# W1 threshold sums in another order, and three row tiles split as rows and turned by DMA

**Profile.** One profiled execution on the slowest core, in us unless ns is written; L12 is line 12 of the kernel. 1 busy time (PEld: TensorE's weight loads), 2 busy tenths in 40 slices (PEclk: granted clock), 3 DMA queues, 4 the chain that ended last, 5 costly groups with the idle time before them and its releaser, 6 DMA issues.

```text
span 150.9 us, 1921 instructions; the slowest of 8 cores (147.7 to 150.9 us)
## 1 busy us (share of the span) xinstructions
PE 133.5 (88%) x702; PEld 67.2 (44%) x702; DVE 105.2 (70%) x211; ACT 84.1 (56%) x138; POOL 45.4 (30%) x35
## 2 busy tenths in 40 slices
PE   1007989899999899999999799999999999999993
PEld 1005587344444443344444454444444444444582
DVE  0369898875899984989889978688778848510110
ACT  3003687069999699979990819777766720000000
POOL 4004999999995000000000000000000000699000
PEclk9999999689999999999999999999999999999999
DMA  3999999999999991000000000000000000004712
GB/s 102 233 288 330 335 319 337 313 325 295 300 349 329 319 343 41 0 0 0 0 4 0 0 0 0 2 4 0 0 0 0 0 0 4 0 0 179 269 39 70
DMA packets 5242, 19.35 MB, mean 128 GB/s; under 512 B 593, under 2 KB 849, under 8 KB 4210
## 3 DMA queue, kind: packets, MB, share of 16 engines
q1 hardware_dynamic: 5234, 19.24, 39.2%
HBM read 17.14 MB, written 2.10 MB: 127 GB/s over the span
## 4 chain that ended last, share of the span: by engine, by line
PE 50%; ACT 24%; DVE 16%; DMA 5%; issue 2%; SPq 0%; ACTq 0%; DVEq 0%
PE ph L731 23%; PE po L757 14%; ACT h L364 5%; ACT h_parts L360 5%; DMA consts_xs<-memory_rows 5%; DVE bn L424 5%; ACT w_q L321 4%; ACT w_q L333 3%; ACT above L332 3%; PE po L830 3%; DVE x L458 2%; DVE w_q L505 2%; DVE conv_sum L603 2%; PE ph L744 2%; PE ps L830 2%
## 5 line engine op out<-in xcount | busy, mean ns | idle before, releaser
L731 PE MATMUL ph<-xt_hi,w_q 128*128 128x512 f16 x128 | 49.5, 387 | 0.5 <-DVE w_q L499 0.5
L731 PE MATMUL ph<-xt_lo,w_q 128*128 128x512 f16 x128 | 49.5, 387 | 0.0
L287 POOL TENSOR_SCALAR w_q<-w_raw 128x512 f16<-128x512 f32 x16 | 34.1, 2157 | 11.1 <-DMA w_raw<-w 11.1
L293 POOL TENSOR_TENSOR x<-x,b_all 128x512 f32<-128x512 f32 x8 | 9.8, 1264 | 82.3 <-DVE b_all L669 82.3
L360 ACT ACTIVATE h_parts<-ph,b_s 128x512 f16<-128x512 f32 x32 | 22.7, 708 | 14.6 <-PE ph L731 14.6
L511 DVE TENSOR_TENSOR h_parts<-h,h_parts 128x512 f16<-128x512 f32 x32 | 22.1, 694 | 12.3 <-ACT h L364 12.3
L364 ACT ACTIVATE h<-ph,b_s 128x512 f32<-128x512 f32 x32 | 22.6, 706 | 0.0
L757 PE MATMUL po<-w_q,h_parts 128*128 128x512 f16 x96 | 21.1, 379 | 0.0
L731 PEld LDWEIGHTS ph<-xt_hi,w_q 128*128 128x128 f16 x128 | 12.7, 99 | 16.6 <-issue 2.1
L731 PEld LDWEIGHTS ph<-xt_lo,w_q 128*128 128x128 f16 x128 | 12.7, 99 | 15.3 <-issue 1.1
L703 PE MATMUL ps<-ident 128*128 128x256 f16 x60 | 10.5, 331 | 10.0 <-DVE x L458 9.8
(11 more groups left out here) (75 smaller groups left out, 122.7 us busy)
## 6 DMA issues: line engine op xcount, KB each, us to landing
w_raw<-w SPq DMA_DIRECT2D x4, 1024.0 KB, 20.1
w_raw<-conv_w SPq DMA_DIRECT2D x4, 1024.0 KB, 20.3
w_raw<-w SPq DMA_DIRECT2D x6, 512.0 KB, 13.7
x<-x_rows SPq DMA_DIRECT2D x4, 512.0 KB, 16.6
out_rows<-x SPq DMA_DIRECT2D x7, 256.0 KB, 2.1
consts_xs<-memory_rows SPq DMA_DIRECT2D x3, 512.0 KB, 21.4
w_raw<-w SPq DMA_DIRECT2D x4, 256.0 KB, 16.5
consts_xs<-memory_first_rows SPq DMA_DIRECT2D x1, 544.0 KB, 4.8
```

Of the source, the lines that this page charges most:

```text
L287: nc.gpsimd.tensor_scalar(w1_q[:, c, :], w1_raw[:, c, :], 0.0, SIGN_SIZE, ALU.is_ge, ALU.subtract).then_inc(w1_signs_made, 1)
L731: last = nc.tensor.matmul(z_bank(g, c)[:, :], w1_q[:, c, k * P:(k + 1) * P], part[:, k, :], start=(k == 0 and part is xt_hi), stop=(k == C ...
```

**Old kernel.**

| what | value |
|---|---|
| median time | 151.62 us |
| the profiled execution's own time | 152.71 us |
| its span, slowest core (core 3) | 150.9 us |
| spans of all cores | 147.7 to 150.9 us |
| mean granted TensorE clock, core 3 / core 7 / the other six | 0.988 / 0.989 / 0.998 to 1.000 |
| TensorE / VectorE / ScalarE / GpSimd busy | 133.5 / 105.2 / 84.1 / 45.4 us |
| share of the chain that ended last: TensorE / ScalarE / VectorE | 50% / 24% / 16% |
| first `layer1(0, 0)` multiplication on core 3 | 27.37 us |
| first `layer1(1, 0)` multiplication on core 3 | 92.52 us |
| last W1 part's size read out by ScalarE on core 3 | 25.89 us |
| last two W1 sums on TensorE on core 3 | 26.33 us |

**Computes.**

```python
m = concat([concat([low_memory[:, 19:], conv(old_memory, conv_w) + conv_b]), concat([short_memory[:, 77:], inputs])])
x = x + m                                    # memory = layernorm(x)
gamma = mean(abs(W));  Wq = clip(round(W / (gamma + 1e-5)), -1, 1)
h = relu(layernorm(x) @ Wq1.T + b1)          # 512 -> 2048
x = x + h @ Wq2.T + b2                       # 2048 -> 512
```

**Patch.** The W1 parts are added up by TensorE in the order 0 to 5, 7, 6, 8 in place of 0 to 8, part 6 is summed by ScalarE in place of VectorE, and the unneeded matmuls between the sums (`warm_up`) are counted anew. Group 1's row tiles 0 to 2 are split into two float16 parts as rows, in SBUF, and each part is turned by a DMA transpose on the SyncE queue; only tile 3 is turned by TensorE and split from PSUM as before. VectorE's order changes with it: tiles 0 to 2 get their variances, roots and normalisation ahead of the convolution's sum, and tile 3 gets a root of its own after it.

```diff
@@ -41,7 +41,7 @@
 W1_PARTS = (2, 2, 2, 2, 4, 1, 1, 1, 1)
 THR_UNIT = 0.5 / (NF * D)
 W2_PARTS = (4, 4, 4, 2, 2)
-DVE_PARTS = ((5, 6, 7), (3, 4))
+DVE_PARTS = ((5, 7), (3, 4))
 MM1_BANKS = 4
 MM2_BANKS = 2
 H32_RING = 4
@@ -49,9 +49,11 @@
 SIGN_SIZE = 0.5
 WARM_ROWS = 6
 WARM_TURN = 3
-W1_SUM_WARM = (0, 0, 0, 10, 0, 5, 3, 0, 0)
+W1_SUM_ORDER = (0, 1, 2, 3, 4, 5, 7, 6, 8)
+W1_SUM_WARM = (0, 0, 0, 14, 5, 0, 0, 2, 0)
 W1_FIRST_CUTS = ((0, 1), (1, 2), (2, CD))
 CONV_TURN_AT = 11
+ROW_TILES = 3
 W2_SIDES_AFTER = (13, 15)
 TILE_ORDER = (2, 3, 0, 1)
 WQ_LEAD = 5
@@ -108,6 +110,8 @@
         xs = consts_xs[:, C_ALL:].rearrange("p (g t d) -> p g t d", g=2, t=T)
         xt_hi = sb("xt_hi", [P, CD, G], F16)
         xt_lo = sb("xt_lo", [P, CD, G], F16)
+        row_hi = sb("row_hi", [P, ROW_TILES, D], F16)
+        row_lo = sb("row_lo", [P, ROW_TILES, D], F16)
         h_parts = sb("h_parts", [P, CF, 2, G], F16)
         h_hi, h_lo = h_parts[:, :, 0, :], h_parts[:, :, 1, :]
         h32 = sb("h32", [P, H32_RING, G], F32)
@@ -191,6 +195,9 @@
         x_turned = sem("x_turned")
         xt_hi_ready = sem("xt_hi_ready")
         xt_ready = sem("xt_ready")
+        row_hi_ready = sem("row_hi_ready")
+        row_lo_ready = sem("row_lo_ready")
+        rows_turned = [sem(f"rows_turned{t}") for t in range(ROW_TILES)]
         nmr_ready = sem("nmr_ready")
         x1_moved = sem("x1_moved")
         x1_biased = sem("x1_biased")
@@ -256,6 +263,12 @@
                 sp.dma_start(conv_wt[:, k * RATE:(k + 1) * RATE, :].rearrange("p r d -> p (r d)"), conv_w[k]).then_inc(
                     conv_w_loaded[k], DMA)
 
+            sp.wait_ge(z_ready, CF)
+            for t in range(ROW_TILES):
+                sp.wait_ge(row_hi_ready, t + 1)
+                sp.dma_start_transpose(xt_hi[:, :, t * P:(t + 1) * P], row_hi[:, t, :]).then_inc(rows_turned[t], DMA)
+                sp.wait_ge(row_lo_ready, t + 1)
+                sp.dma_start_transpose(xt_lo[:, :, t * P:(t + 1) * P], row_lo[:, t, :]).then_inc(rows_turned[t], DMA)
             for t in range(T):
                 sp.wait_ge(x1_biased, T + t + 1)
                 sp.dma_start(out[0, t], x1[:, 0, t, :]).then_inc(out_stored, DMA)
@@ -335,11 +348,18 @@
 
             def first_parts(g, t, bank):
 
-                act.wait_ge(x_turned, g * T + t + 1)
-                if g == 1 and t == 0:
+                if g == 0:
+                    act.wait_ge(x_turned, t + 1)
+                else:
+                    act.wait_ge(x_turned, T + 1 + t - ROW_TILES)
                     act.wait_ge(z_ready, CF)
                 nc.scalar.activation(xt_hi[:, :, t * P:(t + 1) * P], bank[:, :].rearrange("p (c g) -> p c g", c=CD),
                                      ACT.Copy).then_inc(xt_hi_ready, 1)
+
+            def row_first_parts(t):
+
+                act.wait_ge(xln_ready, T + t + 1)
+                nc.scalar.activation(row_hi[:, t, :], xs[:, 1, t, :], ACT.Copy).then_inc(row_hi_ready, 1)
 
             def move(g, t):
 
@@ -396,11 +416,14 @@
                 side_w2(c)
                 if c == 5:
                     root(0, T, 2 * T, 3 * T + 1)
-                if c == 13:
-                    root(1, T, 2 * T, 4 * T + 1)
+                if c == 11:
+                    root(1, T, T + ROW_TILES, 3 * T + 1 + ROW_TILES)
+                if 12 <= c < 12 + ROW_TILES:
+                    row_first_parts(c - 12)
                 if 6 <= c < 6 + T:
                     move(0, c - 6)
-            for t in range(T):
+            root(1, T + ROW_TILES, 2 * T, 4 * T + 1)
+            for t in range(ROW_TILES, T):
                 first_parts(1, t, ps[(t + 1) % 2])
             for t in range(T):
                 move(1, t)
@@ -465,9 +488,14 @@
                                         ALU.subtract, ALU.mult).then_inc(xln_ready, 1)
 
             def second_parts(g, t, bank):
-                dve.wait_ge(xt_hi_ready, g * T + t + 1)
+                dve.wait_ge(xt_hi_ready, t + 1 if g == 0 else T + 1 + t - ROW_TILES)
                 nc.vector.tensor_tensor(xt_lo[:, :, t * P:(t + 1) * P], bank[:, :].rearrange("p (c g) -> p c g", c=CD),
                                         xt_hi[:, :, t * P:(t + 1) * P], ALU.subtract).then_inc(xt_ready, 1)
+
+            def row_second_parts(t):
+                dve.wait_ge(row_hi_ready, t + 1)
+                nc.vector.tensor_tensor(row_lo[:, t, :], xs[:, 1, t, :], row_hi[:, t, :], ALU.subtract).then_inc(
+                    row_lo_ready, 1)
 
             def threshold(w):
 
@@ -620,33 +648,35 @@
                 more_w2(1)
 
             added = link(add_memory(1, T - 1))
-            for t in range(T):
-                if t == T - 1:
-                    more_w2(1)
-                    sum_conv()
-                    after(added)
-                    dve.wait_ge(conv_summed, RATE)
-                    comp_rows = x1[COMP_AT:P, 1, T - 1, :]
-                    nc.vector.scalar_tensor_tensor(comp_rows, conv_sum[COMP_AT:P, :],
-                                                   consts[COMP_AT:P, C_COMP:C_COMP + 1], comp_rows, ALU.mult,
-                                                   ALU.add).then_inc(x1_made, 1)
+            for t in range(ROW_TILES):
                 dve.wait_ge(x1_made, T + t + 1)
                 made = stats(1, T + t, x1[:, 1, t, :])
                 if t > 0:
                     variance(1, T + t - 1, last)
                 last = made
-                if t < T - 1:
+                more_w2(1)
+            variance(1, T + ROW_TILES - 1, last)
+            inverse_root(1, T, T + ROW_TILES, 5, SCALE)
+            for t in range(ROW_TILES):
+                normalise(1, t)
+            for t in range(ROW_TILES):
+                row_second_parts(t)
+                if t < 2:
                     more_w2(1)
-            variance(1, 2 * T - 1, last)
+            sum_conv()
+            after(added)
+            dve.wait_ge(conv_summed, RATE)
+            comp_rows = x1[COMP_AT:P, 1, T - 1, :]
+            nc.vector.scalar_tensor_tensor(comp_rows, conv_sum[COMP_AT:P, :], consts[COMP_AT:P, C_COMP:C_COMP + 1],
+                                           comp_rows, ALU.mult, ALU.add).then_inc(x1_made, 1)
+            more_w2(1)
+            dve.wait_ge(x1_made, 2 * T)
+            variance(1, 2 * T - 1, stats(1, 2 * T - 1, x1[:, 1, T - 1, :]))
             memory_means(1)
-            inverse_root(1, T, 2 * T, 5, SCALE)
-            for t in range(T):
-                normalise(1, t)
-                if t == 1:
-                    more_w2(1)
+            inverse_root(1, 2 * T - 1, 2 * T, 6, SCALE)
+            normalise(1, T - 1)
             more_w2(CF)
-            for t in range(T):
-                second_parts(1, t, ps[(t + 1) % 2])
+            second_parts(1, T - 1, ps[T % 2])
             for n, t in enumerate(TILE_ORDER):
                 finish_tile(0, t, n, y0_banks[t])
             for c in range(CF):
@@ -688,8 +718,8 @@
                 else:
                     pe.wait_ge(abs_summed[0], j + 1 - by_dve)
                 last = nc.tensor.matmul(po[0][:, 0:1], thr_units[:, :], wsum[:, 0, j:j + 1], start=False,
-                                        stop=(j == len(W1_PARTS) - 1))
-                if j == len(W1_PARTS) - 1:
+                                        stop=(j == W1_SUM_ORDER[-1]))
+                if j == W1_SUM_ORDER[-1]:
                     last.then_inc(total_ready, 1)
 
             def w2_total():
@@ -718,7 +748,10 @@
                     pe.wait_ge(out_ready, c - 1)
                 if c == 0:
 
-                    pe.wait_ge(xt_ready, (g + 1) * T)
+                    pe.wait_ge(xt_ready, T if g == 0 else T + T - ROW_TILES)
+                    if g == 1:
+                        for t in range(ROW_TILES):
+                            pe.wait_ge(rows_turned[t], 2 * DMA)
                 elif g == 0:
 
                     pe.wait_ge(w1_quant, c)
@@ -771,7 +804,7 @@
             for t in range(T):
                 turn(0, t, ph[t])
                 warm_up(WARM_TURN)
-            for j, count in enumerate(W1_SUM_WARM):
+            for j, count in zip(W1_SUM_ORDER, W1_SUM_WARM):
                 w1_threshold(j)
                 warm_up(count)
             def turn_conv():
@@ -799,15 +832,8 @@
             conv()
             for c in range(CF):
                 layer2_first(c)
-                if c == CF - 4:
-
-                    turn(1, 0, ps[1])
-                    turn(1, 1, ps[0])
                 if c == CF - 2:
-                    for t in range(2, T):
-
-                        pe.wait_ge(xt_ready, T + t - 1)
-                        turn(1, t, ps[(t + 1) % 2])
+                    turn(1, T - 1, ps[T % 2])
             for c in range(CF):
                 layer1(1, c)
             for t in range(T - 1):
```

**After the run.** Change in run time: +0.97%.

The kernel took 152.83 us after the change (median of six runs, 152.47 to 153.75). Its ratio to the kernel before is 1.0097, with an interval of 1.0054 to 1.0139: slower by about 1.5 us.

A forecast was written before the change was run, and what follows sets the result against it. TensorE, VectorE and ScalarE were taken to pace one another, with TensorE waiting on VectorE's longer work. Sum: 151.6 + 1.2 (later layer) - 0.25 (W1 order) + 0.3 (clock) = 152.8 us, range 150.3 to 155.3.

The forecast's parts named there:

- the W1 term: At the end of the W1 sums: the new order shortens it by about 0.25 us.
- the term for the clock: Share for a clock drop at the gap and a dip denser warm-ups may spare: called half a microsecond, summed as 0.3.
- Three turns and a wait of 0.85 us leave TensorE: Before group 1's first layer: TensorE loses three of four turns (about 1.3 us) and the wait, 2.6 us without new waits.
- the best case of 148.8 us: VectorE's work overlaps better than added up and TensorE never waits: 2.6 + 0.25 us less, the strongest way to end faster.
- TensorE idles 2.8 us before step 14: In group 0's second layer: TensorE wants W2 slice 14 at 86.0 us but gets it at 88.8.
- 0.9 us before the turn: After step 14 ends at 90.5 us, TensorE waits about 0.9 us for tile 3 before turning it.
- ScalarE's delay: ScalarE, with three new copies between its sides, delays VectorE's weight slice 14 by about 1 us, from 87.7 to 88.8.
- The three normalisations: In VectorE's work ahead of weight slice 14: three normalisations of 0.5 us each, entered in the sum as 1.4.
- The weight slice pushed behind the convolution: VectorE reaches W2 slice 14 only after the row work and convolution sums, at 87.7 us, 88.8 with ScalarE; TensorE needs it.
- The six DMA transposes have nine us of slack: Issued from about 80.2 to 84.5 us, they have nine us of slack; no profile row prices them.
- A lower clock behind the gap: The 2.8 us gap may drop some core's clock, as at 27.4 us, where slower matmuls cost 2 us.
- what denser matmuls may spare: The denser warm-ups may spare a clock dip; it shares the half microsecond set aside for the clock.

**Why the prediction was right.**

The forecast was 152.8 us, with 150.3 to 155.3 as its range, and 152.83 was measured. That the two agree to 0.03 us is luck: the W1 term was off by 0.14 us, the term for the clock was a guess, and the kernel before itself had medians of 151.62 and 152.06 us in two sets of runs.

The main cause is a longer chain of work on VectorE, which partly waits for ScalarE, up to group 1's last tile. The change splits tiles 0 to 2 as rows. Ahead of tile 3's normalisation this puts three subtractions of 0.6 us, 0.78 us of waits for ScalarE's copies (one wait of 0.50 us for ScalarE before), a second root of 1.3 us with its trip, and one more weight pass of 0.6 us, together about 4.0 us. That normalisation ended 14.33 us after the pass for W2 slice 11 where it had ended 10.25 us after it. Only 2.92 of these 4.08 us came back through the shorter tail on TensorE, so the second group's first layer began 64.33 us after the first group's in place of 63.17. With the three subtractions given to GpSimd the layer began after 62.54 us and the kernel took 150.71 us, where the kernel after took 152.83.

- *Three turns and a wait of 0.85 us leave TensorE, 2.6 us if nothing else waits.* TensorE's turns did fall from 1.9 to 0.6 us, but this was not where the end was set. The two terms named add up to 2.15 us and not to 2.6, and so the best case of 148.8 us was 0.45 us too low by its own terms.
- *TensorE idles 2.8 us before step 14 (of the 16 of the first group's second layer) and 0.9 us before the turn, and the layer starts 1.2 us later.* Measured: 2.66, 0.61 and 1.16 us. ScalarE's delay was put at 1 us and the two waits were 0.78 us. The three normalisations were said to take 0.5 us each and entered as 1.4; they took 1.46 us.
- *The weight slice pushed behind the convolution is what TensorE waits for.* It was, but this is the step that failed as a cause. With slice 14 put ahead of the convolution's sum, step 14 waited no more, and the layer still began 64.35 us after group 0's on the core that kept its clock: the wait moved to tile 3's turn. The sum came out right because it also followed VectorE through to tile 3.
- *The six DMA transposes have nine us of slack.* They had slack, but less. The issues followed one another 1.3 us apart, the last began 5.8 to 7.3 us ahead of the layer, and all had landed at least 1.6 us ahead of it. The Trainium skill, "DMA: Bandwidth & Descriptors", section "Latency and other measured facts", gives 261 GB/s for a DMA transpose with a non-contiguous middle dimension; by it a part of 128 KB would move in an estimated 0.5 us. The trace shows one issue each 1.3 us and 2.5 us to landing, and the trace decides.
- *The W1 order saves 0.25 us.* Mis-sized: 5.70 us became 5.59, which is 0.11. With this part alone the kernel's ratio to the kernel before was 0.9972 (0.9934 to 1.0011).
- *A lower clock behind the gap may cost 2 us; with what denser matmuls may spare, 0.3 us was added.* Both came. The low clock behind the gap was seen on four of eight cores in the profiled run, and cost 0.43 to 0.94 us each, not 2: part of the slower steps fell into the 0.61 us wait before the turn, which none of the four shows. With the gap filled by 20 unneeded matmuls no core showed it there and the ratio fell from 1.0097 to 1.0050, though the intervals of the two overlap. The Trainium skill, "TensorE: Matmul & The Clock Gate", section "What's actually happening", says that the array runs at one of two rates, set by how busy it has lately been; matmuls of 0.22 us before the wait and about 0.43 us behind it agree. The denser matmuls at the W1 sums spared clock: with the W1 part alone 4 of 72 cores had a mean clock under 0.995 in a run, before it 32 of 200.

The parts can be read from kernels that were timed side by side. The W1 part alone gave 0.9972, which is about 0.4 us less, with an interval that takes in no gain. With the row tiles as well, and the clock kept by the unneeded matmuls, the ratio was 1.0050: 1.2 us more, which is the 1.16 us of the stage. What is left up to 1.0097, 0.7 us, is put down to the lower clock of the kernel as it stands. That last part is not certain, because this kernel was timed in another set of runs, where its median was only 0.14 us above the one with the clock kept.

**What to carry to other kernels.**

Taking work off the busiest engine gives nothing if the engine that feeds it gets more to do ahead of the last item it must deliver; count the feeder's time from a common instruction to that last item, before and after. Where a wait sits between two items of one feeder, changing their order only moves the wait, and one wait in one piece may cost clock besides. Work that is free of the late item may go to an idle engine: that gave 1.8 us here. Putting it behind the late item on the same engine was not tried.

**What had not been expected of the hardware.**

- Joining the waits was worse than leaving them apart. With slice 14 ahead of the convolution's sum, seven of eight cores showed a mean clock of 0.75 to 0.91 from 84 to 94 us in place of four cores at 0.83, and the kernel took 154.73 us.
- Equal waits did not have equal effects. In the kernel after, before step 14 of the first group's second layer, waits of 2.67 us cost cores 4, 5 and 7 their full clock, one of 2.26 us cost core 0 the same, and waits of 2.66 to 2.68 us left cores 1, 2, 3 and 6 at full clock. No run shows what decided it.
- A VectorE pass ran longer beside GpSimd. With the subtractions on GpSimd, one weight pass took 1.15 us in place of 0.68. The Trainium skill, "SBUF — State Buffer", section "SBUF: two separate sides", says that a VectorE operation with two SBUF inputs and a GpSimd operation that reads SBUF take turns at a shared pair of ports. The trace of core 1 agrees: the pass began at 79.87 us and ended at 81.02, which is 0.55 us after GpSimd's first subtraction ended at 80.47. That subtraction, with a VectorE pass of 0.68 us beside its start, took 1.78 us; the third, beside no weight pass, took 1.16.
- A DMA transpose of one part (128 x 512 float16) kept SyncE about 1.25 us to issue, now and then up to 2.08, and landed in 2.5 us as a median, both here and beside GpSimd's work.
